# Cross and self softmax by halves with banks of their own, and four folding steps moved behind the experts

## The chip, the cores and the metric

The kernel runs on the eight cores of one Trainium2 chip (two dies of four cores). Each core holds four sequences of 64 tokens (256 tokens of 256 features, as two pairs of 128), so no core talks to another. The metric is the device time of the slowest core in microseconds (us). Before the change it is 289.32 us, the median of three runs (289.18 to 291.47). Engine names: PE is TensorE, DVE VectorE, ACT ScalarE, POOL GpSimd, SP the queue that issues transfers.

## The reference, cut to what matters

Six sublayers, each followed by a layer normalisation: linear attention, cross attention, self attention with a mixture of eight experts, grouped attention, latent cross attention, and a ternary feed-forward layer.

```python
x = _layernorm(x + _L0_attn_ref(x, ...))          # linear attention
x = _layernorm(x + _L0_xattn_ref(x, ctx, ctx, ...)) # "cross": 16 heads, softmax over 64 context tokens
x = _layernorm(x + _L0_ffn_ref(x, ...))           # "self0": causal softmax, 16 heads, then 8 experts
x = _layernorm(x + _L1_attn_ref(x, ...))          # "self1": grouped attention, 32 heads
x = _layernorm(x + _L1_xattn_ref(x, ctx, ...))    # "latent": q = (x Wq) w_kc_q, one product per head
x = _layernorm(x + _L1_ffn_ref(x, ...))           # ternary weights
```

A softmax here is max, subtract, exp, then a product with the values whose last two columns are ones, so that the sums come out of the same matmuls and are divided out afterwards. The latent attention multiplies two weights per head (`Wq` and `w_kc_q`); the kernel does that product once, ahead of the tokens. That is what is called folding.

## The kernel before

Everything stays in on-chip memory; SP loads the weights in the order in which they are wanted. There is no planner: each engine's program is a list of stages with lags, which `pipelined` (L115) turns into a fixed order by hand: for each unit, the stages in list order, each at its own lag. Semaphores alone tie the engines together. PSUM has eight banks, `ps[:, 0..7]`, each of 512 f32 columns.

Cross and self0 (`soft_pe`, `soft_act`, `soft_dve`) work on two units, one for each pair of sequences. A unit has 16 heads' scores as a tile of 128 x 1024. The order for one unit is: `scores` (PE, L865 and L876, the mask through a bf16 product); `top` and `below_top` (DVE, L1230 and L1237, max and subtraction over all 1024 columns); `exponent` (ACT, L1065); `turn` (PE, L898, eight 128 x 128 transposes into banks 2 and 3); `copy_pt` (ACT copies the first bank, L1077; DVE the second, L1294) into the one tile `pT`; `values` (PE, L932) into the one bank `HEAD_BANK`; `divide_heads` (DVE, L1246 and L1251); `turn_heads` (PE, L947), `copy_av` (ACT, L1091), `project_out` (PE, L971), `add` (DVE, L221) and the normalisation, whose power runs on POOL (L241). PE's order is: scores 0, scores 1, turn 0, values 0, turn 1, turn_heads 0, values 1, project_out 0, turn_heads 1, project_out 1. In the latent attention max, subtraction and exp already run by halves of 512 columns (L1166, L1168, L1128).

`keep_warm` (L791) issues bf16 matmuls of 128 x 512 whose result nobody reads. In self0 ACT also writes the values into their tile (`spread_v`, L1058), splits expert weights into high parts (L1668), and sums the absolute ternary weights (`ternary_sum_act`, L2008); POOL makes six low parts of the expert weights (L1677) between the end of cross and its part in the self0 normalisation (L276).

After the experts the tokens are normalised (`norm_dve`, `norm_pool`, `norm_pe`, `norm_act`; transposes L1733, copy L1740). The grouped attention follows, with 32 folding steps strewn between its stages by `fold_stage` and `FOLD_TURNS`: 16 steps "q" (PE L1787, four matmul instructions each; ACT high part L1823; DVE low part L1837), eight "o" and eight "s". A step uses one of four banks, and from step 4 on PE waits until DVE has freed the bank. Steps 0 to 9 stand between the first projection (L821) and the first scores (L871). The "q" weights come by the transfers of L2241 and L2244.

## Time and profile before

| | |
|---|---|
| median of three runs | 289.32 us (289.18 to 291.47) |
| the profiled execution's own time | 289.24 us |
| its span, slowest core (core 0) | 287.5 us; the eight cores 285.2 to 287.5 |
| busy in it | PE 264.5 (92%), DVE 182.1 (63%), ACT 132.9 (46%), POOL 116.7 (41%) |
| chain that ended last | PE 55%, DVE 8%, issue 4%, ACT 3%, DMA 3%, POOL 1% |

The span runs from the first to the last instruction of the slowest core. The chain that ended last is followed back from the last instruction; the shares say which engine's work it ran through. PE's busy time contains the matmuls of L791, 29.9 us for 108 instructions, which nobody waits for. A busy PE therefore says little: whether a stretch is set by PE has to be read from the timeline, where a row's bracket gives the idle time before it and what ended it.

### The profile page before, as it was taken

To read this page: it belongs to the slowest core of one execution; us is meant where nothing else is said; L and a number is where in the kernel's file an instruction comes from. 1 tells how busy PE (TensorE), PEld (TensorE's weight loads), DVE (VectorE), ACT (ScalarE), POOL (GpSimd) and SP (SyncE) were. 2 spreads that over 40 slices of the span, in tenths; PEclk is the share of its full clock that TensorE was granted. 3 is DMA by queue.
4 is the path that set the end of the run, shared out by engine and by line. 5 is a ranking of instruction groups with operands and counts; after the bars stand their busy time and mean duration, and the time that the engine had idled before them with its cause. 6 is when DMAs were issued, how large, how long until landed. Compare 5 with 4: busy or idle time off the path is not lost.

```text
span 287.5 us, 5179 instructions; the slowest of 8 cores (285.2 to 287.5 us)
## 1 busy us (share of the span) xinstructions
PE 264.5 (92%) x2022; PEld 218.7 (76%) x2033; DVE 182.1 (63%) x384; ACT 132.9 (46%) x276; POOL 116.7 (41%) x120
## 2 busy tenths in 40 slices
PE   8999897897999989888989999999999999989792
PEld 6764375574998989888978875689469999959472
DVE  0275756965488786687743867755318769484845
ACT  1322444875575778545505485634132333254240
POOL 2732001894167686567405030037417656020201
PEclk9997999999999999999999888886688888888678
DMA  7999800056000623559619900000000000000001
GB/s 157 287 346 315 298 30 0 1 194 217 32 2 0 219 86 137 221 188 306 239 31 307 320 0 3 2 0 2 0 0 0 2 0 3 2 0 2 1 0 36
DMA packets 4874, 28.66 MB, mean 100 GB/s; under 512 B 1009, under 2 KB 2033, under 8 KB 3058
## 3 DMA queue, kind: packets, MB, share of 16 engines
q1 hardware_dynamic: 4848, 28.33, 29.7%
q8 instruction: 16, 0.26, 0.4%
q14 instruction: 8, 0.07, 0.1%
q10 hardware_dynamic: 2, 0.00, 0.0%
HBM read 28.07 MB, written 0.26 MB: 99 GB/s over the span
## 4 chain that ended last, share of the span: by engine, by line
PE 55%; DVE 8%; issue 4%; ACT 3%; DMA 3%; POOL 1%; POOLq 0%; DVEq 0%; ACTq 0%; SPq 0%
PE ps L1553 11%; PE ps L1897 7%; PE ps L791 5%; PE ps L1570 5%; PE ps L1918 5%; PE ps L1793 4%; PE ps L1787 3%; DMA big<-in_experts 3%; PE ps L1874 2%; PE ps L971 2%; PE ps L1799 2%; PE ps L898 2%; PE ps L871 1%; PE ps L932 1%; PE ps L821 1%
## 5 line engine op out<-in xcount | busy, mean ns | idle before, releaser
L1553 PE MATMUL ps<-big_r,mid_r 128*128 128x256 f32 x384 | 48.2, 285 | 4.3 <-issue 2.8
L1677 POOL TENSOR_TENSOR mid_r<-big,mid_r 128x512 fp32r<-128x512 f32 (+1 forms) x32 | 48.7, 1550 | 7.6 <-ACT mid_r L1668 7.6
L1553 PEld LDWEIGHTS ps<-big_r,mid_r 128*128 128x128 f32 x384 | 46.5, 191 | 5.9 <-issue 3.5
L241 POOL TENSOR_TENSOR stat<-stat,tables 128x2 f32<-128x2 f32 (+1 forms) x10 | 7.0, 695 | 78.3 <-DVE stat L234 41.3
L791 PE MATMUL ps<-causal,ident_bf 128*128 128x512 bf16 x108 | 29.9, 410 | 1.9 <-issue 0.9
L1668 ACT ACTIVATE mid_r<-big 128x1024 fp32r<-128x1024 f32 x24 | 25.0, 1053 | 0.8 <-DMA big<-in_experts 0.8
L1570 PE MATMUL ps<-mid_r,big_r 128*128 128x256 f32 x192 | 24.2, 283 | 0.0
L1627 DVE TENSOR_TENSOR work<-work,ps 128x256 f32<-128x256 f32 x32 | 13.4, 418 | 16.9 <-ACT work L1603 13.2
L1570 PEld LDWEIGHTS ps<-mid_r,big_r 128*128 128x128 f32 x192 | 23.5, 192 | 0.0
L1630 DVE TENSOR_TENSOR big_r<-work,big_r 128x256 fp32r<-128x256 f32 x32 | 23.3, 741 | 0.3
L1966 POOL TENSOR_TENSOR work<-work 128x512 f32<-128x512 f32 x12 | 19.2, 1598 | 10.0 <-DVE work L1950 10.0
L791 PEld LDWEIGHTS ps<-causal,ident_bf 128*128 128x128 bf16 x117 | 11.8, 105 | 12.5 <-issue 6.1
L1950 DVE TENSOR_TENSOR work<-ps,tables 128x512 f32<-128x512 f32 x24 | 15.5, 686 | 7.3 <-PE ps L1897 6.5
L1608 ACT ACTIVATE big_r<-work 128x256 fp32r<-128x256 f32 x32 | 13.3, 414 | 12.1 <-DVE work L1627 12.1
L1603 ACT ACTIVATE work<-ps 128x256 f32<-128x256 f32 x32 | 12.2, 381 | 13.4 <-PE ps L1553 12.8
L1897 PE MATMUL ps<-x_high,mid_r 128*128 128x256 f32 x96 | 17.5, 305 | 0.0
L1897 PEld LDWEIGHTS ps<-x_high,mid_r 128*128 128x128 f32 x96 | 15.1, 220 | 0.6 <-issue 0.6
L1677 DVE TENSOR_TENSOR mid_r<-big,mid_r 128x1024 fp32r<-128x1024 f32 x7 | 13.6, 1939 | 1.2 <-ACT mid_r L1668 1.2
L898 PEld LDWEIGHTS ps<-tables,work 128*128 128x128 f32 x80 | 9.8, 150 | 5.9 <-issue 2.8
L1837 DVE TENSOR_TENSOR mid_r<-ps,mid_r 128x384 fp32r<-128x384 f32 x16 | 8.6, 556 | 8.0 <-ACT mid_r L1823 7.5
L898 PE MATMUL ps<-tables,work 128*128 128x128 f32 x80 | 12.0, 295 | 1.8 <-ACT work L1065 1.0
L1787 PE MATMUL ps<-big 128*128 128x192 f32 x64 | 12.0, 348 | 0.0
(248 smaller groups left out, 514.9 us busy)
## 6 DMA issues: line engine op xcount, KB each, us to landing
big<-in_experts SPq DMA_DIRECT2D x8, 1536.0 KB, 7.7
big<-in_latent SPq DMA_DIRECT2D x2, 2048.0 KB, 16.2
big<-in_latent SPq DMA_DIRECT2D x1, 2560.0 KB, 12.6
big<-in_ffn SPq DMA_DIRECT2D x1, 2048.0 KB, 25.5
big<-in_latent SPq DMA_DIRECT2D x1, 1536.0 KB, 10.5
big<-in_early SPq DMA_DIRECT2D x1, 1288.0 KB, 11.5
big<-in_early SPq DMA_DIRECT2D x1, 512.0 KB, 5.3
big<-in_early SPq DMA_DIRECT2D x2, 256.0 KB, 6.7
```

Source lines behind the costliest of these rows:

```text
L791: nc.tensor.matmul(ps[:, bank, :], ident_bf[:, :], causal[:, :], start=True, stop=True)
L898: mm = pe.transpose(ps[:, 2 + half, n * P:(n + 1) * P], sd[:, us, (4 * half + n) * P:(4 * half + n + 1) * P], T.ident)
L1553: mm = pe.matmul(ps[:, 2 * n + m % 2, 0:GT], w[:, kc * I + m * P:kc * I + (m + 1) * P], x_parts[:, b, kc, c * GT:(c + 1) * GT], start=y + ...
L1570: mm = pe.matmul(ps[:, 4 + t, 0:D], hidden[:, us, a, m, t * P:(t + 1) * P], expert[slot][b].down[:, m * D:(m + 1) * D], start=m + y == 0, ...
L1630: dve.tensor_tensor(hidden[:, us, 1, m - 1], h_full[:, (m - 1) % 2], hidden[:, us, 0, m - 1].bitcast(F32), ALU.subtract).then_inc(moe.h_lo ...
L1668: nc.scalar.activation(piece_of(w_parts[e % 2][:, 0], n), piece_of(raw[e % 2], n), ACT.Copy).then_inc(moe.w_high.sem, 1)
L1677: ins = eng.tensor_tensor(low[:, own], full[:, own], high[:, own], ALU.subtract)
L1787: mm = pe.matmul(bank[:, kc * QC:(kc + 1) * QC], lw.wq[:, at0 * D + kc * P:at0 * D + (kc + 1) * P], lw.wkcq[:, at0 * QC:(at0 + 1) * QC], s ...
L1897: mm = pe.matmul(ps[:, 2 * t + x, 0:GT], fold_q[:, a, kc, at0:at0 + P], (x_high, XT_r)[b][:, kc, bass.ds(i * GT, GT)], start=y + kc == 0, ...
L1918: mm = pe.matmul(ps[:, 6 + pair, 0:GT], fold_s[a][:, k, x, m], rotated[k % 2][:, b, t, x], start=n + y == 0, stop=n + y == 5)
L1950: ins = dve.tensor_tensor(turned[:, t, 2 * n:2 * n + 2].rearrange("p x (b s) -> p x b s", s=S), halves_in, table, ALU.mult)
L1966: pool.tensor_tensor(turned[:, b, 0::2], turned[:, b, 0::2], turned[:, b, 1::2], ALU.add).then_inc(qry.add.sem, 1)
```

## The change

For cross and self0 alone: max, subtraction and exp run by halves of 512 columns, each half with its own semaphore step, and a half is transposed as soon as its exp is done. Unit 1 gets its own banks for the transposes (0 and 1), its own tile (`pT_second`, in `qts`) and its own bank for the head sums (5), so the waits for the other unit's copy, values and division fall away. ACT copies both halves; DVE none. Dummy matmuls are removed: in cross 6+2 ahead of turn become 2+0 and 4+4 ahead of values become none; in self0 2+2 become 2+0 and 2+2 become none. `ternary_sum_act(1)` moves from the unit in which self0's heads are turned to the front of self0's first unit on ACT.

Behind the experts, folding steps 0 to 3 run on PE and ACT at the head of `norm_pe` and `norm_act`, ahead of the transposes; 2 dummies follow where 12 stood. Their DVE steps stay in the grouped attention. The diff, cut:

```diff
@@ -679,7 +681,10 @@
 
             return (6, 7)[p] if L.kind == "self0" else 6
 
-        HEAD_BANK = {"cross": 4, "self0": 4, "self1": 6}
+        def head_bank(L, u):
+
+            return 6 if L.kind == "self1" else 4 + u
+
         TURNED = {"cross": (6, D), "self0": (6, D), "self1": (2, P)}
 
         def head_values(L, slot):
...
@@ -784,6 +789,16 @@
                         ins = act.activation(vbd[64 * x:64 * x + 64, p, b * P + 64 * x:b * P + 64 * x + 64],
                                              ctx_tok[64 * b:64 * b + 64, p, :], ACT.Copy)
                 ins.then_inc(s.vbd.sem, 1)
+
+        pT_second = qts[:, 0:4, :].rearrange("p a (b t) -> p (a b) t", b=2)
+
+        def turned_exp(L, u):
+
+            return pT_second if u and L.kind in ("cross", "self0") else pT
+
+        def turn_bank(L, u, half):
+
+            return half if u and L.kind in ("cross", "self0") else 2 + half
 
         def keep_warm(bank, n):
 
...
@@ -881,21 +896,28 @@
             def turn(i, k):
 
                 u, us, p, slot, a = at(L, i, k)
-                if not L.kind == "self1":
+                if L.kind == "latent":
                     wait_freed(pe, s.ptc0, u, 1)
-                    keep_warm(2, {"cross": (6, 2), "self0": (2, 2), "latent": (8, 0)}[L.kind][u])
+                    keep_warm(2, (8, 0)[u])
+                elif L.kind != "self1":
+                    if u:
+                        wait_done(pe, s.subbed, 0, 2)
+                    keep_warm(turn_bank(L, u, 0), 2 - 2 * u)
                 else:
                     wait_freed(pe, s.avT, u, 2)
                     if u == 0:
                         pe.wait_ge(fold.dve.sem, FOLD_WIDE)
-                if L.kind != "latent":
+                if L.kind == "self1":
                     wait_done(pe, s.exped, u)
                 for half, copied, full in ((0, s.ptc0, s.pt0), (1, s.ptc1, s.pt1)):
                     if L.kind == "latent":
                         pe.wait_ge(s.normed.sem, s.normed.base + 2 * u + half + 1)
-                    wait_freed(pe, copied, u, 1)
+                    elif L.kind != "self1":
+                        pe.wait_ge(s.exped.sem, s.exped.base + 2 * u + half + 1)
+                    if L.kind in ("self1", "latent"):
+                        wait_freed(pe, copied, u, 1)
                     for n in range(4):
-                        mm = pe.transpose(ps[:, 2 + half, n * P:(n + 1) * P], sd[:, us, (4 * half + n) * P:(4 * half + n + 1) * P],
+                        mm = pe.transpose(ps[:, turn_bank(L, u, half), n * P:(n + 1) * P], sd[:, us, (4 * half + n) * P:(4 * half + n + 1) * P],
                                           T.ident)
                     mm.then_inc(full.sem, 1)
 
...
@@ -916,12 +938,11 @@
             def values(i, k):
 
                 u, us, p, slot, a_unit = at(L, i, k)
-                wait_freed(pe, s.normed, u, 1)
-                if L.kind != "self1":
-                    keep_warm(HEAD_BANK[L.kind], 4 if L.kind == "cross" else 2)
+                if L.kind == "self1":
+                    wait_freed(pe, s.normed, u, 1)
+                wait_done(pe, s.vbd, p)
                 wait_done(pe, s.ptc0, u)
-                wait_done(pe, s.vbd, p)
-                heads, (out_heads, width) = head_values(L, slot), head_sums(L)
+                heads, (out_heads, width), turned_p = head_values(L, slot), head_sums(L, u), turned_exp(L, u)
                 for n in range(8):
                     if n == 4:
                         wait_done(pe, s.ptc1, u)
...
@@ -937,7 +958,7 @@
 
                 u, us, p, slot, a_unit = at(L, i, k)
                 if L.kind != "self1":
-                    wait_done(pe, s.subbed, PAIRS - 1)
+                    wait_done(pe, s.subbed, PAIRS - 1, 2)
                 elif u + 1 < 2 * PAIRS:
                     wait_done(pe, s.ptc0, u + 1)
                 wait_freed(pe, s.avT, u, 1)
...
@@ -990,9 +1011,9 @@
                 run(pe, L, [(scores, g.scores), (turn, g.turn), (latent_values, g.turn), (project_out, g.out + 1)])
                 return
             stages = [(scores, g.scores)] + ([(project, g.project)] if L.kind == "self1" else []) + ([(project_values, g.values_in)] if L.kind != "cross" else [])
-            stages += [(turn, g.turn)] + (fold_stage(fold_pe, 0) if L.kind == "self1" else []) + [(turn_heads, g.out)]
+            stages += [(turn, g.turn)] + (fold_stage(fold_pe, 0, FOLD_EARLY) if L.kind == "self1" else []) + [(turn_heads, g.out)]
             stages += [(values, g.turn), (project_out, g.out)]
-            stages += [(turn_x, g.turn_x)] + (fold_stage(fold_pe, 1) if L.kind == "self1" else [(project, g.project)])
+            stages += [(turn_x, g.turn_x)] + (fold_stage(fold_pe, 1, FOLD_EARLY) if L.kind == "self1" else [(project, g.project)])
             run(pe, L, stages)
 
         def soft_act(L):
...
@@ -1061,8 +1082,14 @@
             def exponent(i, k):
 
                 u, us, p, slot, a = at(L, i, k)
-                wait_done(act, s.subbed, u)
-                act.activation(sd[:, us], sd[:, us], ACT.Exp, scale=L.scale).then_inc(s.exped.sem, 1)
+                if L.kind == "self1":
+                    wait_done(act, s.subbed, u)
+                    act.activation(sd[:, us], sd[:, us], ACT.Exp, scale=L.scale).then_inc(s.exped.sem, 1)
+                    return
+                for c in range(2):
+                    act.wait_ge(s.subbed.sem, s.subbed.base + 2 * u + c + 1)
+                    own = sd[:, us, c * 512:(c + 1) * 512]
+                    act.activation(own, own, ACT.Exp, scale=L.scale).then_inc(s.exped.sem, 1)
 
             def square(i, k):
 
...
@@ -1073,11 +1100,12 @@
 
                 u, us, p, slot, a = at(L, i, k)
                 wait_done(act, s.pt0, u)
-                wait_freed(act, s.av, u, 1, 2 if L.kind == "latent" else 1)
-                act.activation(pT[:, 0:4], ps[:, 2, :].rearrange("p (n t) -> p n t", n=4), ACT.Copy).then_inc(s.ptc0.sem, 1)
                 if L.kind == "self1":
-                    wait_done(act, s.pt1, u)
-                    act.activation(pT[:, 4:8], ps[:, 3, :].rearrange("p (n t) -> p n t", n=4), ACT.Copy).then_inc(s.ptc1.sem, 1)
+                    wait_freed(act, s.av, u, 1)
+                to = turned_exp(L, u)
+                act.activation(to[:, 0:4], ps[:, turn_bank(L, u, 0), :].rearrange("p (n t) -> p n t", n=4), ACT.Copy).then_inc(s.ptc0.sem, 1)
+                wait_done(act, s.pt1, u)
+                act.activation(to[:, 4:8], ps[:, turn_bank(L, u, 1), :].rearrange("p (n t) -> p n t", n=4), ACT.Copy).then_inc(s.ptc1.sem, 1)
 
             def copy_av(i, k):
 
...
@@ -1097,25 +1125,25 @@
 
             g = L.lags
             stages = [(spread_v, g.values_in)] if L.kind == "self0" else []
-            stages += [(copy_pt, g.turn)] + (fold_stage(fold_act, 0) if L.kind == "self1" else [])
+            stages += [(copy_pt, g.turn)] + (fold_stage(fold_act, 0, FOLD_EARLY) if L.kind == "self1" else [])
             stages += [(copy_av, g.out)]
             stages += [(square, g.out + 1)] if not L.norm else []
             stages += [(copy_xt, g.turn_x)] if L.transposes else []
             stages += [(copy_router_xt, g.turn_x + 2)] if L.router else []
-            if L.kind == "self0":
-                stages += [(lambda i, k: k or ternary_sum_act(1), g.out)]
             if L.kind == "cross":
 
                 stages += [(lambda i, k: k or split_high_act(0, 0), g.scores), (lambda i, k: k or split_high_act(0, 1), g.scores),
                            (lambda i, k: k and ternary_sum_act(0), g.out)]
             stages += [(exponent, g.scores)]
+            if L.kind == "self0":
+                stages += [(lambda i, k: k or ternary_sum_act(1), g.project)]
             stages += [(copy_qkv, g.project)] if L.kind != "self1" else []
             if L.kind == "self0":
                 stages += [(copy_last_xt, g.project)]
                 stages += [(split_ahead, g.project)]
             if L.kind == "self1":
                 stages = [(copy_qkv, g.project)] + stages
-            run(act, L, stages + (fold_stage(fold_act, 1) if L.kind == "self1" else []))
+            run(act, L, stages + (fold_stage(fold_act, 1, FOLD_EARLY) if L.kind == "self1" else []))
 
         def latent_act():
 
...
@@ -1223,15 +1251,19 @@
             def bank(u):
                 return score_banks(L, u).rearrange("p c (n t) -> p c n t", t=64)
 
-            def top(i, k):
+            def below_top(i, k):
 
                 u, us, p, slot, a = at(L, i, k)
                 wait_done(dve, s.scored, u)
+                if L.kind != "self1":
+                    for c in range(2):
+                        scored, high = bank(u)[:, c], scores_max[:, us, 8 * c:8 * c + 8]
+                        dve.tensor_reduce(high, scored, AX.X, ALU.max).then_inc(s.maxed.sem, 1)
+                        dve.wait_ge(s.maxed.sem, s.maxed.base + 2 * u + c + 1)
+                        dve.tensor_tensor(sd[:, us, c * 512:(c + 1) * 512].rearrange("p (n t) -> p n t", t=64), scored,
+                                          high[:, :, None].broadcast_to([P, 8, 64]), ALU.subtract).then_inc(s.subbed.sem, 1)
+                    return
                 dve.tensor_reduce(scores_max[:, us].rearrange("p (c n) -> p c n", c=2), bank(u), AX.X, ALU.max).then_inc(s.maxed.sem, 1)
-
-            def below_top(i, k):
-
-                u, us, p, slot, a = at(L, i, k)
                 wait_done(dve, s.maxed, u)
                 wait_freed(dve, s.pt1, u, 2)
                 dve.tensor_tensor(sd[:, us].rearrange("p (c n t) -> p c n t", c=2, t=64), bank(u),
...
@@ -1286,13 +1318,6 @@
                     rotate_kv_dve()
                     split_low(dve, moe.w_low, 0, 0)
 
-            def copy_pt(i, k):
-
-                u, us, p, slot, a = at(L, i, k)
-                wait_done(dve, s.pt1, u)
-                wait_freed(dve, s.av, u, 1, 2 if L.kind == "latent" else 1)
-                dve.tensor_copy(pT[:, 4:8], ps[:, 3, :].rearrange("p (n t) -> p n t", n=4)).then_inc(s.ptc1.sem, 1)
-
             def spread_v(i, k):
 
                 u, us, p, slot, a = at(L, i, k)
...
@@ -1333,8 +1358,8 @@
             if not L.norm:
                 stages += [(post(lambda p, slot: dve_scale_rms(L, p, slot)), g.out + 2),
                            (post(lambda p, slot: dve_mean_square(L, p, slot)), g.out + 1)]
-            stages += [(top, g.scores), (below_top, g.scores)]
-            stages += ([(copy_pt, g.turn)] if L.kind in ("cross", "self0") else []) + (fold_stage(fold_dve, 0) if L.kind == "self1" else [])
+            stages += [(below_top, g.scores)]
+            stages += (fold_stage(fold_dve, 0) if L.kind == "self1" else [])
             stages += [(divide_heads, g.turn), (post(add), g.out)]
             if L.kind == "cross":
                 stages += [(post(lambda p, slot: dve_norm_rms(L, p, slot, two(xo[:, slot], D))), g.out)]
...
@@ -1724,7 +1749,9 @@
 
         def norm_pe():
 
-            keep_warm(1, 12)
+            for n in range(FOLD_EARLY):
+                fold_pe(n)
+            keep_warm(1, 2)
             for n in range(PAIRS // 2):
                 for q in range(2):
                     nc.tensor.wait_ge(norm.x.sem, norm.x.base + 2 * n + q + 1)
...
@@ -1735,6 +1762,8 @@
 
         def norm_act():
 
+            for n in range(FOLD_EARLY):
+                fold_act(n)
             for n in range(PAIRS // 2):
                 nc.scalar.wait_ge(norm.xtr.sem, norm.xtr.base + n + 1)
                 nc.scalar.activation(XT[:, :, 2 * n * P:2 * (n + 1) * P], ps[:, n, :].rearrange("p (k t) -> p k t", k=KC),
...
@@ -1750,14 +1779,14 @@
         TILE_PAIRS = [(0, 0), (1, 0), (1, 1), (2, 1)]
         steps = [("q", h) for h in range(H1)] + [("o", n) for n in range(8)] + [("s", n) for n in range(8)]
         FOLD_BANKS = (4, 5, 2, 3)
-        FOLD_WIDE = 12
+        FOLD_WIDE, FOLD_EARLY = 12, 4
 
         def fold_bank(n):
 
             return ps[:, FOLD_BANKS[n % 4 if n < FOLD_WIDE else n % 2], :]
         FOLD_TURNS = [(2, 2), (3, 3), (2, 2), (2, 2), (2, 2), (2, 2), (3, 3)]
 
-        def fold_stage(do, place):
+        def fold_stage(do, place, done=0):
 
             first = [0]
             for turn in FOLD_TURNS:
...
@@ -1767,7 +1796,7 @@
                 def stage(i, k, lag=lag):
                     turn = lag + 2 * PAIRS * i + k
                     if turn < len(FOLD_TURNS):
-                        for n in range(first[2 * turn + place], first[2 * turn + place + 1]):
+                        for n in range(max(done, first[2 * turn + place]), first[2 * turn + place + 1]):
                             do(n)
                 stages.append((stage, lag))
             return stages
```

`head_sums` and `values` take the bank and the tile from these functions; `soft` counts the halved semaphores twice.

## Rows read from the trace of the kernel before

**Rows 1.** The page: its first line, and the granted clock in 40 slices.
```profile
span 287.5 us, 5179 instructions; the slowest of 8 cores (285.2 to 287.5 us)
...
PEclk9997999999999999999999888886688888888678
```

**Rows 2.** Timeline, cross attention: start us, length us, engine, line, operation, out<-in, count, [idle before].
```profile
32.82 1.23 DVE L1230 TENSOR_REDUCE scores_max<-ps 128x16 f32<-128x1024 f32 x1 [1.74 <-PE ps L876]
...
35.34 1.06 ACT L1065 ACTIVATE work<-work 128x1024 f32<-128x1024 f32 x1 [1.64 <-DVE work L1237]
...
36.45 1.11 PE L898 MATMUL ps<-tables,work 128*128 128x128 f32 x8 [0.74 <-ACT work L1065]
...
37.14 0.60 ACT L1077 ACTIVATE work<-ps 128x512 f32<-128x512 f32 x1 [0.75 <-PE ps L898]
...
37.61 0.68 DVE L1294 COPY work<-ps 128x512 f32<-128x512 f32 x1
...
38.34 1.13 PE L932 MATMUL ps<-work 128*64 128x34 f32 x32
...
39.52 0.26 DVE L1246 RECIPROCAL scores_inv<-ps 128x16 f32<-128x16 f32 x1 [1.23 <-PE ps L932]
...
41.91 1.13 PE L932 MATMUL ps<-work 128*64 128x34 f32 x32
...
44.20 0.42 DVE L221 TENSOR_TENSOR work<-ps,X 128x256 f32<-128x256 f32 x1 [0.41 <-PE ps L971]
```

**Rows 3.** Timeline, latent attention, where the same steps run by halves.
```profile
253.04 0.69 DVE L1168 TENSOR_TENSOR work<-ps,scores_max 128x512 f32<-128x512 f32 x1
...
253.65 0.68 DVE L1166 TENSOR_REDUCE scores_max<-ps 128x8 f32<-128x512 f32 x1
...
254.36 0.69 DVE L1168 TENSOR_TENSOR work<-ps,scores_max 128x512 f32<-128x512 f32 x1
...
254.89 0.62 ACT L1128 ACTIVATE work<-work 128x512 f32<-128x512 f32 x1
```

**Rows 4.** Timeline, self attention of the first layer.
```profile
50.14 0.38 ACT L1033 ACTIVATE work<-ps 128x256 f32<-128x256 f32 x1 [2.14 <-PE ps L821]
...
53.53 12.09 POOL L1677 TENSOR_TENSOR mid_r<-big,mid_r 128x1024 fp32r<-128x1024 f32 x8
...
58.73 1.35 ACT L1058 ACTIVATE work<-ps 64x64 f32<-64x64 f32 x8
...
60.11 0.60 ACT L1077 ACTIVATE work<-ps 128x512 f32<-128x512 f32 x1
60.60 1.05 ACT L1065 ACTIVATE work<-work 128x1024 f32<-128x1024 f32 x1
...
63.84 1.90 ACT L2008 ACTIVATE down_q<-big 128x2048 fp32r<-128x2048 f32 x1
...
63.89 1.13 PE L932 MATMUL ps<-work 128*64 128x34 f32 x32
...
67.42 0.55 POOL L276 TENSOR_TENSOR stat<-stat,tables 128x1 f32<-128x1 f32 x1 [1.80 <-DVE stat L270]
```

**Rows 5.** Timeline, normalisation behind the experts and start of the grouped attention.
```profile
149.01 2.54 PE L791 MATMUL ps<-causal,ident_bf 128*128 128x512 bf16 x11 [0.81 <-DVE X L1656]
...
151.39 0.66 PE L1733 MATMUL ps<-tables,X 128*128 128x128 f32 x4
...
154.23 6.86 PE L1787 MATMUL ps<-big 128*128 128x192 f32 x40
...
161.03 1.29 PE L871 MATMUL ps<-work 64*64 64x512 f32 x8
```

**Rows 6.** Windows: stretch us, its length, PE busy (instructions), granted clock, DMA share, GB/s.
```profile
21.00:25.00 4.00, 3.53 (x10) 0.57 0.95 311
...
44.00:48.00 4.00, 2.52 (x11) 1.00 0.00 0
```

**Rows 7.** The same view after the folding weights of the queries have landed.
```profile
142.00:143.00 1.00, 1.00 0.03 12
```

More of the change, by code:

```diff
@@ L608, in decoder @@
         counted = {n: 0 for n in (SOFT + " " + POST).split()}
+        HALVED = ("cross", "self0", "latent")
         def soft(kind, drop, **k):
@@ L617, in soft @@
                 times = k.get("upp", 1) if n in UNIT_STEPS else 1
-                if kind == "latent" and n in ("maxed", "subbed", "exped", "summed", "inv", "normed"):
+                if kind == "latent" and n in ("summed", "inv", "normed") or kind in HALVED and n in ("maxed", "subbed", "exped"):
                     times *= 2
@@ L931, in values @@
                         rb = slice(64 * b, 64 * b + 64)
-                        mm = pe.matmul(out_heads[rb, m, :], pT[:, n, rb], heads[:, b, {"cross": g, "self0": n, "self1": n % 4}[L.kind], :],
+                        mm = pe.matmul(out_heads[rb, m, :], turned_p[:, n, rb], heads[:, b, {"cross": g, "self0": n, "self1": n % 4}[L.kind], :],
                                        start=True, stop=True)
@@ L963, in project_out @@
                 if L.kind != "self1":
-                    wait_done(pe, s.subbed, PAIRS - 1, 2 if L.kind == "latent" else 1)
+                    wait_done(pe, s.subbed, PAIRS - 1, 2)
                 pairs = {"cross": [(avT[:, us, a], early.x_o, a) for a in range(2)],
```

6 lines of the change are left out of this document (3 added, 3 removed).

## The prediction

> **What bounds the kernel now.** I read the page first, then the chain of waits, then the timeline of the three stretches that the change touches. The page [rows 1] gives the span of the slowest core, 287.5 us, and a granted clock of 0.9 or more up to slice 21, about 0.8 after it (slice 22 begins at 158 us), with dips at slice 3, at slices 27 and 28, and near the end. The reader should see that the clock is whole in both attention stages that lose dummy matmuls. The timeline of cross [rows 2] shows a chain with hardly any overlap: scores, then DVE for 2.5 us, exp 1.06, transposes 1.11, a copy 0.60 and another on DVE 0.68, values 1.13, division. PE looks busy there only because it runs dummies between these. Self0 [rows 4] is the same chain with ACT fuller. Behind the experts [rows 5] ten folding steps stand between the projection at 154 us and the scores at 161.03: PE works without a hole from 154.23, so there PE itself is the path, whereas the dummies before it (149.01, 2.54 us) cover a wait for DVE and POOL.
>
> **Cross.** Durations of the halves come from the latent attention, the nearest stage that has them [rows 3]: from subtraction to the next maximum 0.61 us, from maximum to its subtraction 0.71, a subtraction 0.69, an exp of a half 0.62. Unit 0: maximum at 32.82 [rows 2], subtraction of half 0 done at 34.22, of half 1 at 35.54; unit 1 follows at 36.85 and 38.17. A unit costs DVE 2.64 us instead of about 2.5, so the halves lose 0.3 us of DVE in two units, which is no longer the path, because exp of the first half starts 1.1 us sooner. The Trainium skill, "VectorE: DVE Perf Modes", section "The TRN2 errata", speaks against this edit: "a single large tile pays it once; many small tiles pay it per-tile", of a fixed cost per instruction. By that rule alone the cross stage would get slower by those 0.3 us; the rows agree with its sign, but the path moves off DVE.
>
> Exp of unit 0 ends at 34.9 and 36.2. PE's transposes of a half take about 0.55; from the start of the transposes to the copy there are 0.69 us (36.45 to 37.14, [rows 2]), so the first copy waits for ACT (36.1, since ACT has its second exp first) and the second starts at 36.9 and ends at 37.5. ACT copies follow one another every 0.49 us (60.11 to 60.60, [rows 4]). The second half of values starts at 37.56 where the old values started at 38.34 with both copies there; from the start of values to the division there are 1.18 us (38.34 to 39.52), half of that for half of them, and DVE is free from 38.17: division at 38.2 instead of 39.52, 1.3 us earlier. Unit 1: ACT does exp at 37.4 (held by the copy of unit 0) and 38.2, PE transposes at 38.1 and 38.9, ACT copies at 38.8 and 39.57 to 40.2. The heads of unit 0 are turned at 39.45. Values of unit 1 run 39.7 to 40.8, 2.2 us ahead of 41.91 to 43.0. No wait stands there any more for the division of unit 0 (own bank) nor for four dummies. After them projection, addition (old 44.20, new 42.0) and normalisation follow in the same order, so I take **2.2 us** for cross. Bounds: 1.3 us (only the gain of unit 0 passes on) and 3.1 us (all 14 removed dummies at 0.22 us, by 2.54 us for 11 or 12 of them in [rows 5], had been on the path). I take the walk.
>
> **Self0.** The same walk from the value copies. ACT is the tight engine: `spread_v` of unit 1 starts at 58.73 and takes 1.35 [rows 4], PE's values projection ahead of it does not move. The first copy therefore stays at 60.11. The second copy, taken over from DVE, pushes unit 1's exp from 60.60 to 61.09; its halves end at 61.7 and 62.25 where the whole ended at 61.65. So unit 1's exp is later, not earlier; the gain comes from its transposes, which start on the first half, from the bank of its own and from the dummies gone: transposes at 61.85 and 62.4, turned heads of unit 0 at 62.9, copies to 63.1 and 63.66, values at 63.17 instead of 63.89 [rows 4]. I take **0.7 us**. Bounds: -0.6 us (one more ACT copy of 0.60 on the path and nothing gained) and 1.3 us (six dummies).
>
> The moved sum of ternary weights takes 1.90 us plus the read of the sum. It goes to the front of self0's first unit, where ACT was idle for 2.14 us ahead of 50.14 [rows 4], so I cost it at nothing. If that cover is short, up to 0.2 us is late at the query copy. It leaves 63.84, where nobody waited for it. Behind it on ACT stand the query copy, the last XT copy and the splits of expert weights. POOL's low parts (12.09 us from 53.53) start with the end of cross, so they end at 65.6 less 2.2. POOL's next step waits idle 1.80 us for DVE now (67.42); it loses 0.7 of that, and 1.1 us of slack stays. No transfer is issued by the moved steps; SP's expert loads wait for these low parts and move with them.
>
> **Behind the experts.** Ten steps run in 6.8 us (154.23 to 161.03, [rows 5]): 0.68 each. Four leave the path: 2.72 us. In the norm they take 2.72 plus two dummies 0.43, from 149.01 to 152.16; the transposes stood at 151.39, so they come **0.77 us late**, and with them the copy, the projection and POOL's key spreading. Net gain **1.95 us**. Their weights: the transfers had ended before 142 [rows 7], 7 us ahead, more than the shift upstream can use up. ACT's four copies (about 0.5 each) end with the folding steps, ahead of its wait for the transposes. DVE still owes its four subtractions, which now fall at the time of the projection, where it was idle; PE's step 4 waits for the first of them. If DVE lagged, PE would wait; at 0.68 a step for PE against a DVE subtraction of similar size it catches up. Bounds: 0 (transposes later by all 2.72) and 2.72.
>
> **Sum.** 2.2 + 0.7 + 1.95 = 4.85 us. The profiled execution took 289.24 us for a span of 287.5; 289.24 - 4.85 = 284.4. The median of the runs, 289.32, is 0.08 above it, so the same number serves. With all bounds at their low end the gain is 0.7 us, at their high end 7.1; together neither is likely.
>
> **The clock.** The dummies may have a use: in 21 to 25 us the clock was 0.57 (TensorE at its lower level, 1.2 GHz, most of the time), though PE showed 3.53 us busy [rows 6]. In 44 to 48 us PE was busy for 2.52 of 4 us and the clock stayed 1.00, with more idle than my walk leaves in cross, whose longest hole is 0.8 us. Such a dip costs at most half of PE's busy time in it, 1.8 us. The positions of the later dips will move too, for better or worse by about a microsecond.
>
> **Rivals.** (a) **The clock falls in both attention stages** and stays low until the experts: slower than before. 20 dummies go, which speaks for it; the row at 44 speaks against. A unit has some 4.5 us of matmuls (scores, transposes, values, projection at 1.1 each); four units and the projections make up to 12 us more if doubled: 289.2 - 4.9 + 12 = 296. It decides from 5 us of doubled matmuls on the path. Chance 0.05. (b) **One dip** in one of them: 286.2. Chance 0.08. (c) **The gain ahead of the experts is absorbed** there, by low parts on POOL or by an expert's transfer: only 1.95 stays, 287.3. For it: the chain goes through a transfer of experts on this core; against it: those transfers are released by work that moves too. 0.08. (d) **Self0 gains nothing, or the reduced clock comes earlier.** The clock goes to 0.8 within slice 22, after the folding steps began at 154.23; if these cause it, four of them 8 us earlier bring it forward, at 0.23 of up to 8 us: 1.8 us. Result 285 to 286.5, 0.12. The Trainium skill, "TensorE: Matmul & The Clock Gate", section "Part 1: The HAM clock gate", says that a die goes to 13/16 of its clock once three of its cores run dense matmuls. By that rule it would be there through the experts already, and a shift would change nothing; the trace disagrees, it shows 0.9 or more in slices 10 to 20. (e) **A late dip vanishes** or less work meets the 0.8: 282.8, 0.07. (f) The change does not do what it says (ACT's order keeps a half from being used before the other): cross gives 1.3 only, 285.3; it lies in the forecast's range.
>
> **How the numbers follow.** The forecast, with (f), has 0.60: 284.4, own range 283.2 to 285.8. Rivals (a) to (e) have 0.40 together. About 1% (2.9 us) is what a measurement of this kernel can tell from no change, so faster means below 286.4: forecast 0.60, (e) 0.07, most of (d) 0.09, part of (b) 0.04, which is 0.80. Within 1%: (c) and the rest, 0.15. Slower: (a), 0.05. The range for 8 in 10 leaves out (a), part of (c) and part of (e): 282.3 to 287.3.
>
> **What would show it.** Addition of unit 0 in cross near 42.0 us; self0's values of unit 1 0.7 us further ahead than the stage's shift of 2.2; the sum of ternary weights ending before the query copy; the experts beginning 2.9 us earlier; norm transposes 3.1 us after PE's first fold; scores of the grouped attention 4.85 us earlier. A clock under 1.00 between 34 and 72 us, or PE's step 4 waiting for DVE, would make it wrong.

## The result: 271.3 us, a ratio of 0.936, where 284.4 was forecast

The changed kernel takes 271.33 us, the median of ten runs, beside 289.21 us for the kernel before: a ratio of 0.9362 with a 95% interval of 0.9332 to 0.9392. The forecast was 284.4 us with a range of 282.3 to 287.3. The time lies 11 us under the range. Nine of the ten runs took 270.2 to 271.5 us; in the other, of 297.32 us, cores 0 to 3 had a mean clock of 0.80 to 0.81 and cores 4 to 7 one of 0.98 or more, and the ratio leaves that run out.

The page of the changed kernel (core 1, the slowest; its own time 271.17 us), first line and granted clock, against [rows 1]:

```profile
span 269.4 us, 5138 instructions; the slowest of 8 cores (267.4 to 269.4 us)
...
PEclk9997999999999999999999999999999999999798
```

The clock that stood at 0.8 from slice 22 on, with two slices at 0.6, is 0.9 or more almost to the end. The rest of this section asks the trace how much of the 18 us is that, and how much the change itself.

Timeline of cross, against [rows 2] (start us, length us, engine, line):

```profile
32.74 0.69 DVE L1261 TENSOR_REDUCE scores_max<-ps 128x8 f32<-128x512 f32 x1 [1.75 <-PE ps L891]
...
34.20 0.63 ACT L1092 ACTIVATE work<-work 128x512 f32<-128x512 f32 x1 [0.57 <-DVE work L1263]
...
36.06 0.58 ACT L1106 ACTIVATE work<-ps 128x512 f32<-128x512 f32 x1
...
36.80 1.42 PE L953 MATMUL ps<-work 128*64 128x34 f32 x32
36.90 0.60 ACT L1108 ACTIVATE work<-ps 128x512 f32<-128x512 f32 x1 [0.27 <-PE ps L920]
...
38.26 0.26 DVE L1278 RECIPROCAL scores_inv<-ps 128x16 f32<-128x16 f32 x1
...
39.66 1.20 PE L953 MATMUL ps<-work,qts 128*64 128x34 f32 x32
...
42.03 0.42 DVE L221 TENSOR_TENSOR work<-ps,X 128x256 f32<-128x256 f32 x1 [0.40 <-PE ps L992]
```

Exp of the first half starts 1.46 us after the first maximum instead of 2.52; the values of unit 1 start at 39.66 instead of 41.91; the addition comes at 42.03 instead of 44.20. From the first maximum to the addition there are 9.29 us instead of 11.38.

Timeline of self0, against [rows 4]:

```profile
45.71 1.91 ACT L2037 ACTIVATE down_q<-big 128x2048 fp32r<-128x2048 f32 x1
...
47.96 0.38 ACT L1054 ACTIVATE work<-ps 128x256 f32<-128x256 f32 x1 [0.25 <-PE ps L836]
...
57.93 0.60 ACT L1106 ACTIVATE work<-ps 128x512 f32<-128x512 f32 x1
...
58.42 0.59 ACT L1108 ACTIVATE work<-ps 128x512 f32<-128x512 f32 x1
...
61.17 1.13 PE L953 MATMUL ps<-work,qts 128*64 128x34 f32 x32
...
63.46 0.42 DVE L221 TENSOR_TENSOR work<-ps,X 128x256 f32<-128x256 f32 x1 [0.41 <-PE ps L992]
```

The moved sum of ternary weights ends before the query copy of 47.96, whose wait is PE's. The same addition stood here before:

```profile
66.18 0.42 DVE L221 TENSOR_TENSOR work<-ps,X 128x256 f32<-128x256 f32 x1 [0.40 <-PE ps L971]
```

So from cross's addition to self0's there are 21.43 us instead of 21.98. Together the two stages gave 2.64 us.

Timeline behind the experts, against [rows 5]:

```profile
146.05 2.87 PE L1816 MATMUL ps<-big 128*128 128x192 f32 x16 [0.58 <-DVE X L1681]
...
149.19 0.60 PE L1760 MATMUL ps<-tables,X 128*128 128x128 f32 x4
...
151.92 4.07 PE L1816 MATMUL ps<-big 128*128 128x192 f32 x24
...
155.92 1.09 PE L886 MATMUL ps<-work 64*64 64x512 f32 x8
```

The transposes come 3.14 us after PE's first fold. The scores stand at 155.92, 5.11 us earlier than at 161.03. Everything up to here is the sum of the prediction (4.85). What is left is behind the scores. Windows of the kernel before, from its scores to its end (stretch, its length, busy of PE, PEld, DVE, ACT and POOL with instructions, granted clock, DMA share, GB/s):

```profile
161.00:205.00 44.00, 43.26 (x354) 32.24 (x354) 27.77 (x54) 22.93 (x45) 13.07 (x11) 0.77 0.08 31
205.00:287.50 82.50, 73.70 (x549) 62.95 (x550) 52.56 (x110) 26.18 (x53) 25.73 (x20) 0.80 0.01 4
```

and of the changed kernel, from its scores to its end:

```profile
155.90:199.90 44.00, 42.06 (x386) 29.56 (x385) 29.75 (x60) 23.10 (x47) 14.10 (x13) 1.00 0.14 46
199.90:269.40 69.50, 59.48 (x520) 52.76 (x520) 50.45 (x104) 25.75 (x51) 24.83 (x19) 0.96 0.02 5
```

126.5 us became 113.5 for the same program. DVE's, ACT's and POOL's busy times are equal within 0.3 us; PE's fell from 117.0 to 101.5, and the clock rose from 0.77 and 0.80 to 1.00 and 0.96. So 13.0 us of the gain are clock, in a stretch that the diff touches only through steps 0 to 3. Not all of it is the step from 1.00 to 0.81. On all eight cores of the kernel before, the clock also stood at 0.50, its lower level, for 6.8 us from some point between 196 and 199; on core 0 (PE alone, clock behind the brackets):

```profile
198.60:205.40 6.80, 6.58 (x23) 0.50 0.00 0
```

No core of the changed kernel is below 1.00 between 190 and 210. PE was busy for nearly all of that stretch, so at full clock the same work would take about half: an estimate of 3.4 of the 13.0 us.

### The profile page after: what moved, and what is told of

Read it like the earlier page. It is cut to its first block, busy times and chain, and to the rows that moved or that the text cites. A ratio compares the mean times of both kernels' runs of the same rounds, so it can differ in the third digit from the quotient of the medians.

```text
span 269.4 us, 5138 instructions; the slowest of 8 cores (267.4 to 269.4 us)
## 1 busy us (share of the span) xinstructions
PE 244.3 (91%) x2003; PEld 203.1 (75%) x2003; DVE 180.1 (67%) x388; ACT 135.0 (50%) x284; POOL 116.8 (43%) x120
## 4 chain that ended last, share of the span: by engine, by line
PE 42%; DVE 18%; issue 6%; ACT 3%; DMA 3%; POOL 2%; POOLq 0%; DVEq 0%; ACTq 0%; SPq 0%
PE ps L1578 12%; PE ps L1595 5%; DVE work L1979 4%; PE ps L1816 3%; DMA big<-in_experts 3%; PE ps L806 2%; PE ps L1822 2%; PE ps L1926 2%; PE ps L992 2%; PE ps L1947 2%; PE ps L1828 1%; DVE work_r L1967 1%; PE ps L836 1%; PE ps L953 1%; PE ps L886 1%
## 5 line engine op out<-in xcount | busy, mean ns | idle before, releaser
L806 PE MATMUL ps<-causal,ident_bf 128*128 128x512 bf16 x87 | 21.6, 379 | 0.0
L1926 PE MATMUL ps<-x_high,mid_r 128*128 128x256 f32 x96 | 15.8, 282 | 0.2 <-DVE XT_r L326 0.2
L920 PEld LDWEIGHTS ps<-tables,work 128*128 128x128 f32 x80 | 8.7, 141 | 7.3 <-issue 3.1
L806 PEld LDWEIGHTS ps<-causal,ident_bf 128*128 128x128 bf16 x87 | 8.4, 99 | 7.7 <-issue 0.4
L1926 PEld LDWEIGHTS ps<-x_high,mid_r 128*128 128x128 f32 x96 | 13.3, 189 | 0.7 <-issue 0.7
L1816 PE MATMUL ps<-big 128*128 128x192 f32 x64 | 11.3, 330 | 0.6 <-DVE X L1681 0.6
## 6 DMA issues: line engine op xcount, KB each, us to landing
big<-in_early SPq DMA_DIRECT2D x1, 1288.0 KB, 10.2
```

What stands on the lines that cost most here:

```text
L806: nc.tensor.matmul(ps[:, bank, :], ident_bf[:, :], causal[:, :], start=True, stop=True)
L920: mm = pe.transpose(ps[:, turn_bank(L, u, half), n * P:(n + 1) * P], sd[:, us, (4 * half + n) * P:(4 * half + n + 1) * P], T.ident)
L1816: mm = pe.matmul(bank[:, kc * QC:(kc + 1) * QC], lw.wq[:, at0 * D + kc * P:at0 * D + (kc + 1) * P], lw.wkcq[:, at0 * QC:(at0 + 1) * QC], s ...
L1926: mm = pe.matmul(ps[:, 2 * t + x, 0:GT], fold_q[:, a, kc, at0:at0 + P], (x_high, XT_r)[b][:, kc, bass.ds(i * GT, GT)], start=y + kc == 0, ...
```

## Experiments

The experiments ran on five chips, A to E, each with the kernel before beside it. I count a pair of neighbouring cores (0 and 1, 2 and 3, ...) as fallen where one of them had a mean clock under 0.93. On chip A (the first four kernels) and chip E (the last three) the kernel before took 290.4 and 290.6 us, and all four of its pairs fell in 18 of 19 and in 7 of 7 runs; on B, C and D it took 276.7, 278.3 and 278.1 us, and a pair fell in 1 of 26, 1 of 19 and 0 of 21 runs. Such a mean hides short falls, which the traces of chips C and D show (below). A kernel is compared with the one before on its own chip alone.

### Which part keeps the clock: four kernels on chip A

**The halves alone** (folding part undone):

```diff
-        FOLD_WIDE, FOLD_EARLY = 12, 4
+        FOLD_WIDE, FOLD_EARLY = 12, 0
-            keep_warm(1, 2)
+            keep_warm(1, 12)      # in norm_pe
```

> The changed kernel with its folding part undone: no folding step ahead of the norm transposes, 12 dummies there, ten steps in one row between projection and scores. Theory F (the ten folding steps in one row set off the reduced clock, and four of them ahead of the norm avoid it): the granted clock goes to 0.81 soon after this row again, and the time is the time before less the 2.8 us that the attention stages gave, 286.4 us. Theory D (the 20 dummy matmuls less in cross and self0 avoid it, by less work in the time ahead): the clock stays at 1.00 and the time is 271.3 plus the 1.95 us of the folding part, 273.3 us.

288.11 us, ratio 0.9933 (0.9910 to 0.9956); theory F's 2.8 us under this chip's 290.4 would be 287.6. All four pairs fell in nine runs of ten. Timeline and windows of its slowest core, 6:

```profile
151.24 7.13 PE L1816 MATMUL ps<-big 128*128 128x192 f32 x40
```

```profile
155.00:156.00 1.00, 1.00 (x7) 1.00 (x7) 0.82 (x3) 0.67 (x2) 0.00 (x0) 0.93 1.11 344
156.00:157.00 1.00, 1.00 (x6) 1.00 (x6) 0.86 (x2) 0.67 (x2) 0.00 (x0) 0.81 1.04 311
```

The ten folding steps are one row again (40 instructions), and on this core the clock falls within it, between 155 and 156 us. In the kernel before, on core 0, it fell just ahead of 160 (PE alone):

```profile
159.00:160.00 1.00, 1.00 (x8) 0.97 0.81 299
160.00:161.00 1.00, 1.00 (x7) 0.81 1.21 344
```

That is 4 to 6 us after the row begins (here at 151.24, before at 154.23), but other cores widen the span. On core 0 of this run the clock falls only behind the row:

```profile
150.35 6.67 PE L1816 MATMUL ps<-big 128*128 128x192 f32 x40
```

```profile
157.00:158.00 1.00, 1.00 (x11) 0.98 0.99 328
158.00:159.00 1.00, 1.00 (x11) 0.81 0.51 213
```

Over all fallen cores of the six traces that show the long fall, it comes 3.6 to 7.9 us after the row's start, on some of them up to 1.2 us behind its end. It moves with the row and is not tied to the time since the start. Theory D falls.

**The folding part alone** (on the kernel before):

```diff
-            keep_warm(1, 12)
+            for n in range(FOLD_EARLY):   # 4, and the same for fold_act in norm_act
+                fold_pe(n)
+            keep_warm(1, 2)
```

`fold_stage` leaves out the steps that are done by then.

> The kernel before with the folding part alone: four steps and two dummies ahead of the norm transposes, cross and self0 as before with all dummies. Theory F: the clock stays at 1.00, time 271.3 + 2.8 = 274.1 us. Theory D: the clock falls to 0.81 near 158 us, time 289.2 - 2 = 287.2 us.

273.99 us, ratio 0.9448 (0.9398 to 0.9497), no pair fallen in four runs. Its page:

```profile
span 272.2 us, 5170 instructions; the slowest of 8 cores (269.8 to 272.2 us)
...
PEclk9999999999999999999999999999999999999898
```

The number is theory F's (274.1). These two kernels show it for chip A: the folding part (four steps moved ahead, ten dummies fewer) keeps the clock, and with 16.4 us it is nearly the whole gain where the clock falls otherwise.

**The changed kernel with the removed dummies put back:**

```diff
-                    keep_warm(turn_bank(L, u, 0), 2 - 2 * u)
+                    keep_warm(turn_bank(L, u, 0), {"cross": (6, 2), "self0": (2, 2)}[L.kind][u])
+                else:                                                   # in values
+                    keep_warm(head_bank(L, u), 4 if L.kind == "cross" else 2)
```

> The changed kernel with the removed dummies of cross (6+2 ahead of turn, 4+4 ahead of values) and self0 (2+2 and 2+2) put back, halves and own banks kept. Theory F: clock 1.00, time 271.3 plus at most the 20 dummies at 0.22 us, so 271.3 to 275.7 us. Theory D: clock 0.81 after the norm, time 285 to 289 us.

273.95 us, ratio 0.9442 (0.9390 to 0.9494), no pair fallen. That is the time of the folding part alone: with its dummies in place the halving brings nothing that the time of the kernel shows. On its core 0 the addition of cross, 10.76 us behind its first maximum at 32.98:

```profile
43.74 0.42 DVE L221 TENSOR_TENSOR work<-ps,X 128x256 f32<-128x256 f32 x1 [0.40 <-PE ps L994]
```

**The kernel before with fewer dummies, nothing else:**

```diff
-                    keep_warm(2, {"cross": (6, 2), "self0": (2, 2), "latent": (8, 0)}[L.kind][u])
+                    keep_warm(2, {"cross": (2, 0), "self0": (2, 0), "latent": (8, 0)}[L.kind][u])
-                if L.kind != "self1":                                   # in values
-                    keep_warm(HEAD_BANK[L.kind], 4 if L.kind == "cross" else 2)
```

> The kernel before with the dummies of cross and self0 cut to those of the changed kernel (2 and 0 ahead of turn, none ahead of values), nothing else. Theory F: clock 0.81 as before, time 287 to 289.2 us. Theory D: clock 1.00, time about 271.3 + 4.9 - 1 = 275 us.

288.49 us, ratio 0.9923 (0.9893 to 0.9954); all four pairs fell in eight runs of ten, two and three of them in the others. On core 0 the addition comes 9.83 us behind the first maximum (32.02):

```profile
41.85 0.42 DVE L221 TENSOR_TENSOR work<-ps,X 128x256 f32<-128x256 f32 x1 [0.40 <-PE ps L969]
```

On its core 1 it took 11.15 us, with a dip of the clock there. Windows of PE alone (clock behind the brackets), core 1 and then core 0:

```profile
38.00:40.00 2.00, 2.00 (x35) 0.59 0.03 10
```

```profile
38.00:40.00 2.00, 2.00 (x34) 1.00 0.01 3
```

This is rival (b) of the prediction, on cores 1 and 3 of eight (11.15 us on both), at a price of 1.3 us each. In the profile of the changed kernel no core shows it. The four kernels divide the attention stages (first maximum to cross's addition, that to self0's addition, us):

| kernel | cross | self0 |
|---|---|---|
| before | 11.38 | 21.98 |
| fewer dummies alone (core 0) | 9.83 | 21.35 |
| halves and own banks, dummies kept | 10.76 | 22.09 |
| changed | 9.29 | 21.43 |

Fewer dummies alone gives 2.18 of the 2.64 us. Halves and own banks give about 0.5 with dummies (0.62 less 0.11) or without (0.54 less 0.08).

### The change where the clock does not fall: chip C

> The changed kernel, unaltered, beside the kernel before on one chip. The last four kernels ran where the kernel before itself kept its clock near 1.00 and took 276.7 us, so there are two cases. Where the kernel before keeps its clock, this shows the change without any gain of clock: my sum of 4.85 us gives a ratio of 0.982, about 271.8 us. Where the kernel before falls to 0.81, ratio 0.936 again, about 271.3 us.

273.26 us beside 278.30: ratio 0.9829 (0.9806 to 0.9852), 5.0 us. The sum of the prediction was 4.85, ratio 0.982. Its page:

```profile
span 270.9 us, 5129 instructions; the slowest of 8 cores (267.5 to 270.9 us)
...
PEclk9999999999998999999889999999999899999898
```

The small falls at slices 12, 19 and 20, and 31, are short stretches at 0.81 on cores 0 to 3, two of them while the experts run. The first on core 0 (PE alone):

```profile
83.00:90.00 7.00, 7.00 (x53) 0.81 0.01 2
```

They last 4.5 to 9.2 us, and the clock comes back to 1.00 while the experts' matmuls go on. The mean clock of the kernel before on this chip, 0.965 to 0.986 in 18 of its 19 runs, is close to that of the changed kernel, 0.970 to 0.996, and the slowest core of each run has 0.966 to 0.976 before and 0.971 to 0.974 changed, so the 5.0 us hold little gain of clock.

### What in the row of ten does it: hole, late loads, dummies, two steps

Four edits of the kernel before, first on chip B, where that kernel hardly ever falls:

```diff
 # hole in the row (fold_pe): step 6 waits for DVE's step 5
-                pe.wait_ge(fold.dve.sem, n - 3 if n < FOLD_WIDE + 2 else n - 1)
+                pe.wait_ge(fold.dve.sem, 6 if n == 6 else n - 3 if n < FOLD_WIDE + 2 else n - 1)
 # late loads (SP)
             sp.wait_ge(moe.down.sem, PAIRS * E)
+            sp.wait_ge(fold.psum.sem, 10)
 # two norm dummies (norm_pe)
-            keep_warm(1, 12)
+            keep_warm(1, 2)
 # two steps early: the folding part alone, with
+        FOLD_WIDE, FOLD_EARLY = 12, 2
```

> The kernel before, with the loads of the last folding weights (L2246, L2247) issued only after the tenth folding step, so that no transfer runs beside the row of ten. Theory T (the clock falls because the row coincides with transfers at the full rate): the clock stays at 1.00 and the time is about 276 us, plus what the later loads cost the steps that wait for them. Theory R (the row of ten alone is enough): clock 0.81 soon after the row, time 289 us or somewhat more.

277.12 us, ratio 1.0006 (0.9990 to 1.0023): the later transfers cost nothing.

> The kernel before with 2 dummies in place of 12 ahead of the norm transposes, the row of ten untouched. Theory M (the 12 dense bf16 dummies ahead of the row are what brings the clock down): clock 1.00, time about 276 us. Theory R (the row of ten steps): clock 0.81, time 289 us.

277.65 us, ratio 1.0032 (1.0018 to 1.0046). Ten dummies fewer ahead of the norm transposes do not help. The transposes start no later, at 151.19 on core 0 of this run, so the dummies did lie in a wait, as the prediction read [rows 5]. But they also held the clock: without them PE stood idle for 1.89 us, and on six of eight cores the clock was at its lower level for 3.4 us from 150.8 to 153.3 us on. With the 12 dummies, in the profiled runs of the late loads and the hole on this chip, it was 1.00 there on all cores. Core 0, PE alone:

```profile
151.19 1.11 PE L1733 MATMUL ps<-tables,X 128*128 128x128 f32 x4 [1.89 <-DVE X L1717]
```

```profile
151.00:154.00 3.00, 2.81 (x11) 0.50 1.03 403
```

In the changed kernel four folding steps stand there, and no core shows this.

> The kernel before with two instead of four folding steps (and two dummies) ahead of the norm transposes, so a row of eight, about 5.4 us, stands behind the projection. Theory R with a limit between six and ten steps: either 275.5 us with the clock at 1.00 or 287.5 us with 0.81; the clock fell 4 to 5.6 us after a row of ten had begun, so I expect it to fall, on the edge.

275.38 us, ratio 0.9933 (0.9916 to 0.9950), 1.3 to 1.9 us faster.

> The kernel before with one hole in the row of ten: PE's step 6 waits until DVE has done steps 0 to 5, some 1.3 us without matmuls. Same steps, same place, same 12 dummies. Theory R (an unbroken row is what counts): the clock stays at 1.00, time about 276 us although PE waits. Theory P (the place and number of steps behind the projection count): clock 0.81, time 290 us.

277.74 us, ratio 1.0046 (1.0032 to 1.0060): the price of the hole is 1.1 to 1.3 us.

The kernel before lost a pair in 1 of 26 runs on this chip. Beside it the late loads lost one in 1 of 9 runs, two norm dummies one or two in 2 of 9, two steps early one in 3 of 7, the hole none in 8. The mean clock of the fallen cores of these variants, 0.885 to 0.908, lies where that of the kernel before lies on chip A (0.883 to 0.911); none of these runs has a trace. So the clock can fall with 2 dummies in place of 12, and two steps moved are no guard. On chip C:

> The kernel before with a hole of some 1.3 us in the row of ten steps (step 6 waits for DVE's step 5). Where the kernel before falls to 0.81: theory R (an unbroken row) gives a clock of 1.00 and about 277.7 us, theory P (place and number of the steps) a clock of 0.81 and 290 us or more. Where it does not fall, both give 277.7 us and nothing is told apart.

278.65 us, ratio 1.0013.

> The kernel before with 2 instead of 12 dummies ahead of the norm transposes. Where the kernel before falls to 0.81: theory M (the dense dummies ahead of the row bring the clock down) gives 1.00 and 277.5 us; theory R gives 0.81 and 289 to 290 us. Where it does not fall: 277.5 us in both.

280.39 us, ratio 1.0082 (1.0062 to 1.0102), in the profiled run with a mean clock of 0.959 to 0.979: fewer dummies there went with a lower clock, not a higher one. Its trace shows all eight cores going to 0.81 at 161.7 to 163.4 us, 5.8 to 7.4 us after their row of ten began, and back after 5.1 us (cores 0 to 3) or 15.1 us (cores 4 to 7). On core 4, whose row begins at 154.52, PE alone:

```profile
162.00:176.00 14.00, 13.48 (x114) 0.81 0.01 2
```

> The kernel before with the transfers beside the row of ten issued behind it. Where the kernel before falls to 0.81: theory T (row plus transfers at the full rate) gives 1.00 and 277 us; theory R gives 0.81 and 289 to 290 us. Where it does not fall: 277 us in both.

277.77 us, ratio 0.9987. On chip D:

> The kernel before with a hole in the row of ten (step 6 waits for DVE's step 5). Where the kernel before falls to 0.81: theory R (unbroken row) gives 1.00 and 277.7 us, theory P (place and number) 0.81 and 290 us. Elsewhere both give 278 us.

278.02 us, ratio 1.0013 (0.9981 to 1.0044).

> The kernel before with the transfers issued behind the row of ten. Where the kernel before falls: theory T (row plus transfers) gives 1.00 and 277 us, theory R 0.81 and 289 to 290 us. Elsewhere both give 277 us.

277.42 us, ratio 0.9964 (0.9936 to 0.9992).

> The kernel before with two folding steps ahead of the norm transposes, a row of eight left. Where the kernel before falls: 0.81 and 288 us if eight in a row are still too many, 1.00 and 275.4 us if not; since six are not and ten are, and the clock fell 4 to 5.6 us after a row of ten began, I expect it to fall. Elsewhere 275.4 us.

276.56 us, ratio 0.9944 (0.9916 to 0.9972). Two steps early gained 1.3 to 1.9 us on chips B and D, where the trace above has 2.4 us for four.

Chips C and D have no trace of the kernel before, but those of its variants can be laid side by side, one profiled run each:

| kernel, chip | steps behind the projection | transfers beside them | cores at 0.81 within 8 us of the row's start |
|---|---|---|---|
| two norm dummies, C | ten in a row | yes | 8 of 8 |
| two steps early, D | eight in a row | yes | 4 of 8 |
| hole, C and D | six, hole, four | yes | 0 of 16 |
| late loads, C and D | ten in a row | no | 0 of 16 (two at 168 us) |
| changed, C | six in a row | yes | 0 of 8 |

A long row with transfers beside it goes with the fall in each of them. One run each does not prove it.

On chip E the kernel before fell on all four pairs in seven runs of seven.

> The kernel before with a hole in the row of ten (step 6 waits for DVE's step 5). Where the kernel before falls to 0.81: theory R (unbroken row) gives 1.00 and 278 us, theory P (place and number) 0.81 and 290 us. Elsewhere both give the time before, within 0.5%.

291.1 us, the slowest core again at the reduced clock, but only one or two pairs of four fell in each of three runs. Mean clock by core:

```profile
core 5: 273.8 us, clock 0.996
core 6: 289.3 us, clock 0.900
core 7: 289.2 us, clock 0.901
```

Timeline and windows of PE on core 6:

```profile
153.95 4.09 PE L1787 MATMUL ps<-big 128*128 128x192 f32 x24
159.21 3.44 PE L1787 MATMUL ps<-big 128*128 128x192 f32 x16 [1.17 <-DVE mid_r L1837]
```

```profile
157.00:158.00 1.00, 1.00 (x7) 0.96 0.91 287
158.00:159.00 1.00, 0.04 (x1) 0.81 0.95 332
```

On this pair the clock had fallen by 158, that is, at the end of the first six steps and before the hole could act. Six steps in a row are then enough, 12 dummies and the norm ahead of them. Theory R, with an unbroken row of ten as the condition, fails on this pair; but 5 of 12 pairs fell in the three runs, where the kernel before lost 28 of 28 on this chip, so the hole seems to help without being a guard.

> The kernel before with the transfers issued behind the row of ten. Where the kernel before falls: theory T (row plus transfers) gives 1.00 and 277.5 us, theory R 0.81 and 289 to 290 us. Elsewhere both give the time before, within 0.5%.

289.32 us, two or three pairs of four fallen in two runs. Timeline and windows of PE on core 0, which fell:

```profile
153.85 7.04 PE L1787 MATMUL ps<-big 128*128 128x192 f32 x40
```

```profile
157.00:158.00 1.00, 1.00 (x8) 1.00 0.00 0
158.00:159.00 1.00, 1.00 (x8) 0.92 0.00 0
159.00:160.00 1.00, 1.00 (x7) 0.81 0.00 0
```

The DMA share is 0.00 while the clock falls. The transfers are not needed for it; that two pairs escaped in one run and one in the other suggests that they add to it, on two runs' evidence. Theory T fails as a condition.

> The changed kernel with its folding part undone. Where the kernel before keeps its clock, the halves give what the trace after showed for the attention stages, 2.8 us, a ratio of 0.990. If they give nothing there, the gain of 1.7% on that kind of chip came from the folding part and from the moved dips of the clock. Where the kernel before falls, 0.993 again.

288.31 us, ratio 0.9915 (0.9890 to 0.9941), three or four pairs fallen: chip A's result for this kernel once more.

## Why the prediction missed

**Cross: right.** 2.2 us forecast, 2.09 measured from maximum to addition. Division at 38.26 (38.2 forecast), values of unit 1 at 39.66 (39.7), addition at 42.03 (42.0). But the sum was never divided between its two edits, and the experiments show that the dummies carry most of it. The dummies had been in the way of transposes and values.

**Self0: right.** 0.7 us forecast, 0.55 measured; ACT was the tight engine, as the walk had it (copies at 57.93 and 58.42).

**The moved sum, POOL and the queues: right,** cost nothing. **Behind the experts: near.** 1.95 us forecast; from the end of the experts' last addition (148.73 and 145.99) to the scores there were 12.30 us and are 9.93, 2.37 us, of which a part is the end of the old row, already at 0.81. The transposes were 0.54 us late instead of 0.77.

**The step that failed is the clock.** The prediction put the time behind the scores at nothing, with dips that might move "by about a microsecond", and let the 0.8 stand as a given of the kernel's second half. It measured 13.0 us, of which an estimated 3.4 are the stretch at 0.50 and the rest the 0.81. The trace of before had the fall within slice 22, and rival (d) read from that a link to the folding steps, but took it to one side only: steps earlier, fall earlier. That taking four steps out of the row could leave the fall out altogether was no rival at all. Rival (e), less work at 0.8, had the sign and 1.6 us instead of 13. On chip C, where the step counts little, the same sum gave the ratio to a thousandth, with some luck: in the trace of the result attention gave 2.64 us for 2.9 and the part behind the experts 2.37 for 1.95, which nearly cancels.

The Trainium skill, "TensorE: Matmul & The Clock Gate", section "Part 1: The HAM clock gate", has a peak-current limiter that takes a die to 13/16 of its clock, 0.81. The level agrees with these rows. That it takes a whole die fits one run of the changed kernel, that of 297.32 us, and not chip E, where cores 6 and 7 fell alone, beside 4 and 5 at 0.996.

**What stays open:** what exactly makes the clock fall. Shown is that on chips A and E it falls with the steps as they were, and that on chip A it never fell in eight runs with four of them ahead of the norm; the changed kernel itself had one run of ten with a die at 0.81. Neither the unbroken row nor the transfers are a condition on chip E, though the traces of chips C and D have the fall behind the row only with both. The 12 dummies are none either: with 2 in their place the clock fell on all eight cores on chip C and in two runs of nine on chip B. That kernel never ran on chips A or E, so how much of the protection there is owed to the steps and how much to the dummies is not shown. Why chips differ, and why the clock comes back within 3 to 15 us on C and D and stays down to the end on A and E, stays open too.

## What to carry to other kernels

Where a trace shows the granted clock falling in the middle and staying down, look at what PE did in the few microseconds ahead of the fall, and cost a change of that stretch at the whole remaining time at both clocks, here 126.5 and 113.5 us, as a case with its own chance. Divide a sum between edits that are made together: here 20 dummies of about 0.22 us had taken 2.2 us of the path, half of their length, and four fifths of the attention's gain came from taking them out. Ask of each dummy whether it fills a wait and whether it holds the clock: the ten ahead of the norm did both, and needed other work in their place. Measure on more than one chip before a gain of some per cent is put down to a kernel.

## What the runs showed of the hardware

- The same kernel took 289.2, 290.4 and 290.6 us on some chips and 276.7, 278.1 and 278.3 us on others, with a median of the mean clocks of 0.90 on chips A and E, and 0.97 to 0.99 on B, C and D; it is not noise of a run.
- Cores went to 0.81 in neighbouring pairs, the two of a pair within 0.3 us of each other, each counted from its own core's start, and pairs of one run up to 4.2 us apart (fewer dummies, chip A: core 7 at 155.1, core 1 at 159.3). Where any fell, it was one to four pairs of a run.
- On the traces with the long fall it came 3.6 to 7.9 us after a row of f32 matmuls of 128 x 192 had begun, in part behind the row's end, on one core with a DMA share of 0.00. There the experts' 75 us of matmuls ahead of it held 1.00; on chips C and D they did not on the cores that show the short stretches (0.81 for 4 to 15 us, near 82 to 86 and 131 to 136 us).
- On every core with the long fall, and on no other, the clock was at 0.50 for 6.8 or 10.2 us from between 192 and 199 us.
- With 20 dummies fewer the clock dipped to 0.59 in cross on two cores of eight, and took 1.3 us there.
- With 2 dummies in place of 12 ahead of the norm, and nothing else there, six of eight cores stood at 0.50 for 3.4 us from between 150.8 and 153.3 us.
